# Rank matmuls of a routed attention stage moved behind the next unit's first transposes

### What does this kernel compute?

```python
x = x + tanh(g_xattn[0]) * _L0_xattn_ref(_layernorm(x), ctx, ctx, ...)   # 16 heads of 8 channels
x = x + tanh(g_ffn[0])   * _L0_ffn_ref(_layernorm(x), Wg, W1, W2, W3)    # top 2 of 8 experts
x = x + tanh(g_xattn[1]) * _L1_xattn_ref(_layernorm(x), ctx, ...)
x = x + tanh(g_ffn[1])   * _L1_ffn_ref(_layernorm(x), Wg, bg, W1, W2)    # top 2 of 8 experts
# in _L0_ffn_ref:
top_w, top_i = jax.lax.top_k(xf @ Wg, 2)
top_w = jax.nn.softmax(top_w, axis=-1)
y = jnp.einsum('enh,ehc->enc', jax.nn.silu(h) * g, W3)
```

### What does the change do?

On TensorE the ranks leave the end of the turn of unit u, where they were those of unit u - 2; they now come behind the first eight transposes of the next turn, ahead of the value projection. On VectorE the steps that turn ranks into rows, with the denominator and its inverse, are taken together at the head of the turn, instead of being spread between the steps of the attention. The counting of the table (`t_count`, `t_read`) moves ahead of them, two waits are added around the table, and one call of the ranks moves into the first expert step. Nothing on GpSimd or ScalarE is edited.

```diff
 # VectorE
             def it_a(u, s):
+                if isinstance(u, int) and u == UT:
+                    t_count(0)
+                if isinstance(u, int) and u == UT + 1:
+                    t_read(0)
+                if has(u - 3):
+                    r_pos(u - 3)
+                    denominator(1, u - 3, 2)
+                    r_own(u - 3)
+                    r_sum(u - 3)
+                    inverse(1, u - 3, 2)
+                    r_keep(u - 3, 1 - s)
                 if has(u + 3):
...
-                if isinstance(u, int) and u == UT:
-                    t_count(0)
-                if isinstance(u, int) and u == UT + 1:
-                    t_read(0)
-                if has(u - 3):
-                    r_pos(u - 3)
                 if has(u - 2):
                     r_ln(u - 2, s)
-                if has(u - 3):
-                    r_own(u - 3)
                 if has(u):
                     a_vs(u, s)
-                if has(u - 3):
-                    r_sum(u - 3)
                 if has(u + 1):
                     a_max(u + 1, 0)
-                if has(u - 3):
-                    r_keep(u - 3, 1 - s)
...
-                if has(u - 3):
-                    denominator(1, u - 3, 2)
                 if has(u + 1):
                     a_max(u + 1, 1)
-                if has(u - 3):
-                    inverse(1, u - 3, 2)
 # TensorE
                 if has(u):
                     a_pt(u, s, 0)
                     a_pt(u, s, 1)
+                if isinstance(u, int) and u == UT + 1:
+                    pe.wait_ge(S("table"), 1)
+                if has(u - 3):
+                    r_rank(u - 3)
+                if has(u):
                     a_v(u, s)
...
                     a_pv(u, s, 3)
-                if has(u - 2):
-                    r_rank(u - 2)
                 if isinstance(u, int) and u == UT:
+                    pe.wait_ge(S("lgs"), u - 1)
                     t_row(0)
...
                 b_step(t, t, t, 4)
                 if t == 0:
+                    r_rank(UA - 3)
                     a_at(UA - 1)
```

### Where does the old version spend its time?

One profiled execution on the slowest core, in us unless ns is written; L12 is line 12 of the kernel. 1 busy time (PEld: TensorE's weight loads), 2 busy tenths in 40 slices (PEclk: granted clock), 3 DMA queues, 4 the chain that ended last, 5 costly groups with the idle time before them and its releaser, 6 DMA issues.

```text
span 578.3 us, 14722 instructions
## 1 busy us (share of the span) xinstructions
PE 510.4 (88%) x4438; PEld 416.0 (72%) x4439; DVE 410.6 (71%) x1690; ACT 317.3 (55%) x777; POOL 234.2 (40%) x328
## 2 busy tenths in 40 slices
PE   0589999999999979889999999987989997997997
PEld 0257777777777757767778887876878976877897
DVE  4676877878778868667665567673777995675883
ACT  1358867667666667435555555554552555443453
POOL 2510144445445365555100456530467764023330
PEclk9999998989889899899999999995997999897899
DMA  9502000100001021126654344320000112000011
GB/s 253 230 10 82 13 28 29 36 27 27 27 27 35 31 69 40 34 67 180 194 155 136 102 119 118 88 70 15 23 24 15 45 43 62 9 1 0 2 38 37
DMA packets 48126, 36.80 MB, mean 64 GB/s; under 512 B 6466, under 2 KB 43970, under 8 KB 47812
## 3 DMA queue, kind: packets, MB, share of 16 engines
q1 hardware_dynamic: 31332, 21.13, 12.3%
q0 software_dynamic: 4640, 9.45, 5.7%
q10 hardware_dynamic: 12096, 5.51, 3.4%
HBM read 22.44 MB, written 13.63 MB: 62 GB/s over the span
## 4 chain that ended last, share of the span: by engine, by line
PE 64%; DVE 16%; issue 10%; ACT 4%; POOL 3%; DMA 1%; POOLq 1%; DVEq 0%
PE bank L1547 14%; PE bank L1577 9%; PE bank L1740 5%; PE bank L1837 5%; PE bank L1724 4%; PE bank L1560 3%; PE bank L1917 3%; PE bank L1725 3%; PE bank L1726 3%; DVE Pr L864 2%; PE bank L1825 2%; DVE xn L838 2%; PE bank L1567 2%; POOL sent L439 1%; DVE hgg L1420 1%
## 5 line engine op out<-in xcount | busy, mean ns | idle before, releaser
L439 POOL DMA_INDIRECT sent<-xr,rowu x64 | 62.7, 980 | 87.4 <-DVE rowu L969 72.7
L455 POOL DMA_INDIRECT yg<-done,gidx x64 | 63.8, 997 | 54.2 <-PE bank L1547 21.6
L1577 PE MATMUL bank<-QK 128*64 128x256 f32 x512 | 72.5, 406 | 7.7 <-ACT QK L578 5.4
L1163 DVE TENSOR_TENSOR act<-sil,bank 128x256 f32<-128x256 f32 x80 | 33.6, 420 | 34.0 <-ACT sil L640 33.0
L590 ACT ACTIVATE PT<-bank 128x512 f32<-128x512 f32 x64 | 36.4, 601 | 32.2 <-PE bank L1547 31.5
L1577 PEld LDWEIGHTS bank<-QK 128*64 128x64 f32 x512 | 33.7, 144 | 26.7 <-issue 7.1
L640 ACT ACTIVATE sil<-bank 128x256 f32<-128x256 f32 x80 | 30.7, 384 | 40.3 <-PE bank L1726 40.3
L860 DVE TENSOR_REDUCE mx<-bank 128x8 f32<-128x512 f32 x64 | 44.2, 690 | 11.2 <-PE bank L1577 9.8
L1740 PE MATMUL bank<-f0w_s,aT 128*128 x320 | 49.5, 277 | 0.7 <-DVE yb L1169 0.6
L424 POOL TENSOR_TENSOR ve<-mv,half 128x4 f32<-128x4 f32 (+1 forms) x40 | 10.3, 257 | 96.9 <-DVE mv L827 96.8
L864 DVE TENSOR_TENSOR Pr<-bank,mx 128x512 f32<-128x512 f32 x64 | 43.7, 682 | 0.5
(11 more groups left out here) (220 smaller groups left out, 1354.8 us busy)
## 6 DMA issues: line engine op xcount, KB each, us to landing
xb<-sent SPq DMA_DIRECT2D x80, 64.0 KB
done<-yb ACTq DMA_DIRECT2D x80, 64.0 KB
xs<-x_dram SPq DMA_DIRECT2D x4, 512.0 KB, 7.0
cT<-ctx_t_dram SPq DMA_DIRECT2D x16, 128.0 KB, 2.1
f0w_s<-f_w_dram SPq DMA_DIRECT2D x1, 2048.0 KB, 10.4
Pr<-ctx_t_dram SPq DMA_DIRECT2D x8, 256.0 KB
QK<-ctx_tok_dram SPq DMA_DIRECT2D x8, 256.0 KB
out_dram<-xs SPq DMA_DIRECT2D x8, 256.0 KB, 2.3
```

Of the source, the lines that this page charges most:

```text
L439: nc.gpsimd.indirect_dma_start(sent, bass.IndirectOffsetOnAxis(ap=rowu[:, s, 2 * k + c:2 * k + c + 1], axis=0), xr[:, s, c, :], None).then ...
L455: nc.gpsimd.indirect_dma_start(yg[:, s, j, :], None, done[u // (U4 // HALVES)], bass.IndirectOffsetOnAxis(ap=gidx[:, s, j:j + 1], axis=0)) ...
L1577: last = mm(bank[g % 2][L * b:L * (b + 1), 256 * p:256 * (p + 1)], QT[:, s, g, t:t + L], Kb[:, s, :, t:t + L], start=True, stop=True)
```

### What were the times without the change?

| | |
|---|---|
| time, median of 3 runs | 578.3 us (576.29 to 579.92) |
| profiled execution, its own time | 580.14 us |
| profiled execution, span | 578.3 us |
| mean granted TensorE clock | 0.944 |
| TensorE matmul busy | 510.4 us (88%) |
| VectorE busy | 410.6 us (71%) |
| ScalarE busy | 317.3 us (55%) |
| GpSimd busy | 234.2 us (40%) |

### What happened to the run time?

Faster: a run takes 1.8% less time than it did.

The changed kernel took 568.53 us (median of 10 runs, 565.21 to 571.72) beside 579.87 us before (10 runs, 576.11 to 582.1), a ratio of 0.9817 with a 95% interval of 0.9784 to 0.985. The profiled execution has a span of 568.3 us.

What follows compares the result with a forecast made beforehand. TensorE was taken to set the attention turn. From 578.3 us, 5.9 us for filled idle time and 4.5 us for fewer clock drops were subtracted, giving 568 us, range 558 to 578.

Steps and rivals of the forecast that it cites:

- The clock: Attention turns: closing TensorE's idle gap removes most drops to 1.2 GHz, about 1 us in each of some 7, 4 to 5 us.
- The fill: Attention turns: transposes put first fill TensorE's 0.78 us idle time, winning about 0.4 us a unit, 5.9 us over 14 units.
- work on VectorE stays the same but moves: VectorE in attention: positions, rows and inverse go ahead of the two normalisations, with unchanged work and nothing lost.
- find their data ready: TensorE's five small rank matmuls, now of the unit before and behind the transposes, need not wait for VectorE's chosen experts.
- The first subtraction: VectorE's first subtraction, 0.8 us ahead of the score matmuls needing its bank, is delayed; an estimated 0.3 us of that is used.
- The strongest way to a slower kernel: VectorE, waiting for ranks at its turn's head, becomes the limit; score matmuls wait 0.4 us more per unit: 584 us; slower 0.10.

### Why was the prediction right, and where its sum was not?

The time, 568.5 us, and the direction came as forecast. The sum was 578.3 us less 5.9 us (0.4 us of TensorE's idle time filled in each of 14 turns) less 4.5 us (fewer falls of the clock). Both mechanisms are there, but the two terms were the wrong way round: the clock gave some 9 us, and 1 to 2 us are left for the fill. That their sum came within a microsecond is luck, as the two errors cancel.

- **The clock, put at 4 to 5 us, is the main cause.** Before, TensorE stood idle for 0.6 to 0.9 us in one piece, waiting for VectorE's chosen experts, and behind it the clock fell from 2.4 to 1.2 GHz in about every other turn: those turns took 14.6 us, the others 12.5 us. After the change the clock stayed at 2.4 GHz over 110 us of turns (1.00 beside 0.92), and the turns that had been long took 12.4 to 13.4 us. Putting five idle transposes into this wait of the kernel before, with nothing moved, gave 569.3 us beside 578.6 us, ratio 0.9851 (0.9811 to 0.9892): nearly the whole gain without any of the reordering. The term was too small because it priced the 2 us of one value projection at 1 us, while the transposes ahead of it and the score matmuls behind it were slow as well: with the idle transposes, each of the six turns that had a fall became 1.5 to 1.6 us shorter (14.6 to 13.0 us in the loop), 9.6 us in all. What is left for the order, 569.3 beside 568.5 us or 0.9851 beside 0.9817, is not clear of noise.
- **The fill, put at 0.4 us a turn and 5.9 us in all, was won and lost again in the same turn.** The value projection does start 0.41 us earlier behind the mark of its turn, VectorE's reciprocal of the softmax sums (0.87 beside 1.28 us). But a turn without a fall took 12.50 us, as it had before (12.52 us). The step that failed is that "work on VectorE stays the same but moves", so that "nothing is lost" by it. With the rows made early, GpSimd's scatters start 2.48 instead of 4.84 us behind the mark, and its subtraction of 1.28 us, which comes behind them, 7.33 instead of 9.71 us. There it met VectorE's weights for two columns: 0.15 us became 1.45 (the second weight, L934), or 0.22 became 1.98 (the first, L930). By the turns of the loop this cost 4.6 us. VectorE then reached the last maximum 0.47 us late. Cutting the subtraction from 512 to 32 columns (the rest of the low part left out) gave 563.6 us, with both weights back at 0.14 to 0.32 us, and turns of 12.05 and 12.45 us; the same cut in the old order with the wait filled gave 570.7 us, and turns of 12.4 and 12.85 us. Each beside its own runs of the kernel before, that is 0.9745 and 0.9828, a difference of 0.8% or 4.8 us, part of which is one more fall of the clock in the second; by the loop's turns it is 0.36 us each, close to the 0.4 forecast. In the changed kernel's last two turns, which have no subtraction, the 0.4 us shows without any edit: 10.84 beside 11.26 us, 6.50 beside 6.93.
- **That the ranks would "find their data ready"** held in five of the loop's eight turns. In the other three they still waited 0.51 to 0.54 us for VectorE's chosen experts, each time in the turn behind a first weight of 1.98 us; with the subtraction cut to 32 columns this wait is gone.
- **The first subtraction is some 0.3 us later, "so nothing is lost"**: it ended 5.23 instead of 4.79 us behind the mark, 0.44 us later, and in 100 us of turns the score matmuls waited for it four times, 1.4 us in all. A small miss, which stays with the subtraction on GpSimd cut (1.4 us again).
- **The strongest way to a slower kernel**, VectorE held up by the ranks at the head of its turn, did not come: its first step on the ranks (L954) starts right behind the normalisation in the turn shown, at 108.50 us, with no idle time before it. The 0.4 us of waiting that it priced for every turn came in every other one at most, by the later subtraction.

How VectorE was held is read from its second weight (L934). The Trainium skill, page "SBUF — State Buffer", section "SBUF: two separate sides", says that VectorE and GpSimd share one pair of ports by an exclusive lock, which a VectorE operation with two SBUF inputs needs against a GpSimd one that reads SBUF, and that the loser blocks fully. The trace agrees: L934 has two SBUF inputs and ended 0.03 us behind the subtraction. Which of the two held the pair first no run here shows, since the record of L934 begins 0.13 us ahead. L930, of one tile and a scalar, was stretched too; that it met the subtraction is shown by the cut, why it needed what the subtraction held is not.

What stays open: what decides, behind a wait of about 0.65 us, whether the clock falls. It is not the length of the wait alone: with VectorE's part of the change alone it fell behind one wait of 0.68 us and not behind another; and with the subtraction cut in the kernel before, executions of the same program had clocks of 0.947 and 0.957 and took 577 and 569.6 us. Every other turn is 0.35 to 0.9 us longer without a fall. In the old order TensorE then stands idle for 0.33 to 0.40 us behind the ranks, in three of the loop's four longer turns, where the loop of two turns returns to its head, and the profile shows nothing that it waits for; in the new order the score matmuls wait about 0.4 us for the first subtraction in these turns, and the stretched first weight adds the rest. What the idle time at the head of the loop is no run shows.

### To carry to other kernels

A short wait of TensorE can cost what runs behind it at the lower clock, here 1.6 us, and not only its own 0.6 to 0.9 us: look at the granted clock in the stretch after each wait before pricing what fills it, and put idle work into the wait: if that alone wins the time, as it did here, the clock was the cause. When an order is made earlier on one engine, follow what it releases: here earlier rows moved GpSimd's work by 2.4 us, onto VectorE instructions that it then blocked. A tiny instruction with a long record that ended together with another engine's was the sign of it here.

### What did the runs show of the hardware?

- In the kernel before, waits of TensorE of 0.6 to 0.9 us in one piece were followed by a clock of 0.50 over the next 2 us and more, in six of 13 turns. The Trainium skill, page "TensorE: Matmul & The Clock Gate", section "A second HAM failure mode: psum-queue depth-cycling", tells of a kernel whose short idle times between groups of matmuls let the clock swing; the trace agrees, with a granted clock that went between 1.00 and 0.50 and turns of 14.6 us beside 12.5 us. In the changed kernel waits of 0.54 us and 0.45 us with the ranks between them were followed by no fall in 110 us.
- One program, the kernel before with the subtraction cut, ran at two mean clocks in four executions: 577.05 and 577.26 us at 0.947 and 0.946, 569.58 and 569.63 us at 0.957 and 0.958.
- VectorE instructions on 2 columns lasted up to 1.98 us beside a GpSimd subtraction of 1.28 us, and 0.14 to 0.32 us in the turns in which that subtraction was cut to 0.26 us.
